# Setup of a 64-batch transformer kernel reordered: ids first, key products and bias split inside the first batch's tower

## What was changed

The ids and the constants get a semaphore of their own, and VectorE turns the ids and hands them over before it waits for the other loads. The key products move on TensorE from the setup to a place behind the scores of batch 0 and ahead of `chunks(0)`, into other PSUM banks; ScalarE copies them after its exponentials of batch 0. VectorE reads the bias products out of PSUM after its part of `chunks(0)` and splits them after `half_sums(0)`.

```diff
-            load(ids_rows[0:ids.shape[0], :], ids)
-            load(cst[:, :], consts)
+            sp.dma_start(ids_rows[0:ids.shape[0], :], ids).then_inc(ids_loaded, 16)
+            sp.dma_start(cst[:, :], consts).then_inc(ids_loaded, 16)
...
         def _(pe):
-            pe.wait_ge(loaded, 16 * LOADS)
...
-            pe.wait_ge(tensor_loaded, 4 * 16)
-            for four in range(2):
-                pe.wait_ge(setup_read, 5 + 2 * four)
+            def keys():
+                for four in range(2):
+                    for half in range(2):
+                        rows = slice(64 * half, 64 * half + 64)
+                        for n in range(4):
+                            mm = pe.matmul(ps_wide[four][:, 512 * half + n * EXPERTS:512 * half + (n + 1) * EXPERTS],
+                                           wq_rows[rows, 4 * four + n, :], key_rows[rows, 4 * four + n, :], start=True, stop=True)
+                        mm.then_inc(setup_keys, 1)
                 for half in range(2):
                     rows = slice(64 * half, 64 * half + 64)
-                    for n in range(4):
-                        mm = pe.matmul(ps_pair[half][:, n * EXPERTS:(n + 1) * EXPERTS], wq_rows[rows, 4 * four + n, :],
-                                       key_rows[rows, 4 * four + n, :], start=True, stop=True)
+                    pe.wait_ge(keys_taken, 2 * half + 2)
+                    for n in range(HEADS):
+                        mm = pe.matmul(ps_wide[half][0:3, n * EXPERTS:(n + 1) * EXPERTS], bq3[rows, n, :], key_rows[rows, n, :],
+                                       start=True, stop=True)
                     mm.then_inc(setup_keys, 1)
...
-            pe.wait_ge(setup_read, 9)
-            pe.wait_ge(key_bias_ready, 1)
+            pe.wait_ge(setup_read, 5)
+            pe.wait_ge(tensor_loaded, 4 * 16)
             pe.wait_ge(rots_loaded, 16 * HEADS)
             tail(-2, groups=False)
+            pe.wait_ge(abs_taken.sem, abs_taken.at(0, TILES))
+            keys()
             chunks(0)
+            pe.wait_ge(key_bias_taken, 1)
             attend(0)
             attention_out(0)
             second_ffn(0)
+            pe.wait_ge(key_bias_ready, 1)
             linear_attention(0)
...
             exponentials(0, range(EARLY_HEADS, HEADS))
+            keys()
             attention_out(0)
...
-            dve.wait_ge(loaded, 16 * LOADS)
+            dve.wait_ge(ids_loaded, 16 * 2)
...
             dve.tensor_copy(ids_rows[0:n_ids, :], ids_f[0:n_ids, :]).then_inc(ids_clamped, 1)
+            dve.wait_ge(setup_psum, 1)
+            dve.tensor_copy(ids_col[:, :], ps_tr[:, 0:P])
+            dve.drain()
+            dve.tensor_copy(ids_now[:, :], ids_col[:, 0:TILES]).then_inc(ids_ready.sem, 1)
+            dve.wait_ge(loaded, 16 * LOADS)
...
-            dve.wait_ge(setup_read, 9)
-            ids_ahead(0)
+            dve.wait_ge(setup_read, 5)
             tail(-2, groups=False, next_one=False, gathered_first=True)
             ids_ahead(1)
             thresholds(0, BITS_2)
             thresholds(0, BITS_3)
             chunks(0)
+            key_biases()
             for n in range(HEADS):
                 pick(0, n)
...
             half_sums(0)
+            split_key_biases()
             second_ffn(0)
```

More of the change, by code:

```diff
@@ L241, in halves_bank @@
             return (ps_wide[0][:, 0:512], ps_wide[0][:, 512:1024], ps_pair[0], ps_pair[1])[n % 4]
+        ids_loaded = sem("ids_loaded")
         loaded = sem("loaded")
@@ L255, in build @@
         setup_keys = sem("setup_keys")
+        keys_taken = sem("keys_taken")
+        key_bias_taken = sem("key_bias_taken")
         key_bias_ready = sem("key_bias_ready")
@@ L717, in _, with keys @@
             act.activation(bias_row[:, :], ps_pair[1][0:1, 0:3 * P], ACT.Copy).then_inc(setup_read, 1)
[L718 to L722, removed]
+            def keys():
+                for four in range(2):
+                    for half in range(2):
+                        act.wait_ge(setup_keys, 2 * four + half + 1)
+                        act.activation(key_x[:, 4 * four:4 * four + 4, half, :],
+                                       ps_wide[four][:, 512 * half:512 * half + 512].rearrange("p (n e) -> p n e", e=EXPERTS),
+                                       ACT.Copy).then_inc(keys_taken, 1)
             def turned(it, n, scale=None, bias=None):
@@ L923, in _ @@
             dve.sem_inc(setup_scaled, 1)
-            dve.wait_ge(setup_psum, 1)
-            dve.tensor_copy(ids_col[:, :], ps_tr[:, 0:P])
             dve.wait_ge(setup_psum, 6)
@@ L929, in _, with key_biases, split_key_biases @@
             dve.sem_inc(setup_read, 1)
[L932 to L940, removed]
+            def key_biases():
+                dve.wait_ge(setup_keys, 6)
+                for half in range(2):
+                    ins = dve.tensor_copy(key_bias_f[:, :, half, :], ps_wide[half][0:3, :].rearrange("p (n e) -> p n e", e=EXPERTS))
+                ins.then_inc(key_bias_taken, 1)
+                dve.drain()
+            def split_key_biases():
+                for part in range(2):
+                    step(dve.tensor_copy(key_bias[:, :, :, :], key_bias_f))
+                    step(dve.scalar_tensor_tensor(key_bias_f, key_bias[:, :, :, :], cst[0:3, C_PART + part:C_PART + part + 1], key_bias_f,
+                                                  ALU.mult, ALU.add))
+                dve.tensor_copy(key_bias[:, :, :, :], key_bias_f).then_inc(key_bias_ready, 1)
             def normalise(it, source, to):
```

## The program it belongs to

```python
h = emb[x] + pos[:, :x.shape[1], :]            # 64 x 256 ids; everything else follows from this
...
qh = q_tok @ Wq.T + bq                          # experts: 8 heads, two halves of 64
sub_scores = jnp.einsum('nhcf,hcef->nhce', qh.reshape(-1, H, 2, HALF), keys)
s, idx = jax.lax.top_k(sub_scores, K)           # then the best 8 pairs, their table rows, gelu, mix
```

## The kernel as it stood

| what | before |
|---|---|
| time, median of 3 | 10822.66 us (10792.94 to 10823.21) |
| the profiled execution's own time | 10794.76 us |
| its span | 10792.9 us |
| mean granted TensorE clock | 0.743 |
| VectorE, GpSimd, TensorE, ScalarE busy | 77%, 74%, 62%, 36% |
| chain that ended last, by engine | POOL 51%, DVE 19%, issue 19%, PE 8% |
| granted clock, 26 to 39 us | 1.00 |
| granted clock, 98 to 112 us | 0.50 |

### Profiler output for the unedited kernel

One profiled execution on the slowest core, in us unless ns is written; L12 is line 12 of the kernel. 1 busy time (PEld: TensorE's weight loads), 2 busy tenths in 40 slices (PEclk: granted clock), 3 DMA queues, 4 the chain that ended last, 5 costly groups with the idle time before them and its releaser, 6 DMA issues.

```text
span 10792.9 us, 168314 instructions
## 1 busy us (share of the span) xinstructions
PE 6693.8 (62%) x20046; PEld 3849.0 (36%) x20046; DVE 8321.7 (77%) x41127; ACT 3856.4 (36%) x10954; POOL 7977.6 (74%) x8205
## 2 busy tenths in 40 slices
PE   4666666666666666656666666666666666666663
PEld 3333333333333333333333333333333333333331
DVE  6787787787777877877877778778778787787783
ACT  1333333333333333333333333333333333333332
POOL 2777777777777777777777777777777777777777
PEclk7777777777777777777777777777777777777776
DMA  1333333333333333333333333333333333333333
GB/s 39 104 104 104 105 104 104 104 102 104 104 103 105 104 103 105 104 104 105 104 104 104 104 105 103 103 105 103 104 106 104 104 105 104 105 103 104 105 103 98
DMA packets 448034, 1103.28 MB, mean 102 GB/s; under 512 B 150127, under 2 KB 184238, under 8 KB 446958
## 3 DMA queue, kind: packets, MB, share of 16 engines
q0 software_dynamic: 393920, 1076.63, 34.9%
q1 hardware_dynamic: 53038, 17.77, 0.6%
HBM read 1085.34 MB, written 8.45 MB: 101 GB/s over the span
## 4 chain that ended last, share of the span: by engine, by line
POOL 51%; DVE 19%; issue 19%; PE 8%; DMA 2%; DVEq 1%; ACT 0%; POOLq 0%; SPq 0%; ACTq 0%; PEldq 0%
POOL ring L432 51%; DVE half_i L1120 5%; DVE half_s L1115 4%; PE ps_mix L643 3%; DMA ring<-table,x_index 2%; DVE expert L1159 2%; DVE best_p L1146 1%; DVE ring L1191 1%; DVE masked_v L1155 1%; DVE best_s L1140 1%; PE ps_pair L618 1%; PE ps_pair L621 1%; PE ps_wide L634 1%; PE ps_wide L524 1%; PE ps_wide L491 1%
## 5 line engine op out<-in xcount | busy, mean ns | idle before, releaser
L432 POOL DMA_INDIRECT ring<-table,x_index x8192 | 7969.4, 973 | 2699.1 <-issue 2465.1
L643 PE MATMUL ps_mix<-ring,cst 128*128 128x512 f32 x4096 | 2449.1, 757 | 805.5 <-ACT ring L798 805.5
L798 ACT ACTIVATE ring<-ring,value 128x128 f32<-128x128 f32 x8192 | 2452.3, 387 | 550.8 <-DVE value L1198 550.8
L1191 DVE SCALAR_TENSOR_TENSOR ring<-ring,x_expert 128x128 f32<-128x128 f32 x8192 | 1838.8, 286 | 1008.4 <-DMA ring<-table,x_index 1003.7
L643 PEld LDWEIGHTS ps_mix<-ring,cst 128*128 128x128 f32 x4096 | 989.2, 250 | 2060.3 <-issue 1166.3
L565 PE MATMUL ps_wide<-masked_v,weights 128*128 128x272 f32 x4096 | 1006.3, 400 | 27.5 <-DVE picked L1063 23.5
L485 PE MATMUL ps_tr<-cst,xhat 128*128 128x128 f32 x512 | 150.1, 389 | 1311.9 <-DVE xhat L953 1311.9
L565 PEld LDWEIGHTS ps_wide<-masked_v,weights 128*128 128x128 f32 x4096 | 759.0, 190 | 290.6 <-DVE picked L1063 117.7
L1191 DVE DVE_READ_ACCUMULATOR ring<-ring,x_expert 128x1 f32 x8192 | 662.2, 81 | 0.0
L1067 DVE TENSOR_REDUCE hashed<-picked 128x136 f32<-128x544 f32 x512 | 548.3, 1071 | 47.1 <-issue 0.4
L485 PEld LDWEIGHTS ps_tr<-cst,xhat 128*128 128x128 f32 x512 | 68.7, 180 | 1443.1 <-DVE xhat L953 1416.7
(11 more groups left out here) (209 smaller groups left out, 10300.7 us busy)
## 6 DMA issues: line engine op xcount, KB each, us to landing
emb_rows<-emb SPq DMA_DIRECT2D x15872, 0.5 KB
ring<-table,x_index POOLq DMA_INDIRECT x8192, 3.0
out<-out_rows SPq DMA_DIRECT2D x128, 64.0 KB
w_sb<-w POOLq DMA_DIRECT2D x2, 512.0 KB, 6.3
b_row<-ids_safe SPq DMA_DIRECT2D x62, 1.0 KB
ring<-wq POOLq DMA_DIRECT2D x1, 512.0 KB, 8.0
ring<-keysT POOLq DMA_DIRECT2D x1, 512.0 KB, 8.7
ring<-wblk SPq DMA_DIRECT2D x1, 256.0 KB
```

The lines of the kernel that those rows point to most:

```text
L432: pool.indirect_dma_start(out=ring[:, g % RING, s, :, :].rearrange("p a d -> p (a d)"), out_offset=None, in_=table, in_offset=bass.Indirec ...
L643: mm = pe.matmul(ps_mix[:, :, :], ident, ring[:, g % RING, 4 * n:4 * n + 4, 1, :], start=(first and n == 0), stop=(g % (GROUPS // TILES) = ...
L798: ins = act.activation(ring[:, g % RING, s, 1, :], ring[:, g % RING, s, 1, :], ACT.Copy, scale=value[:, g % RING, s:s + 1])
L1191: ins = dve.scalar_tensor_tensor(row, row, 1.0, x_expert[:, t, :], ALU.mult, ALU.mult, accum_out=dot[:, g % 2, s:s + 1])
```

## On the chip

Change in run time: +0.42%.

| what | before | after |
|---|---|---|
| time, median of 6 runs each | 10822.93 us (10792.94 to 10829.76) | 10867.73 us (10856.45 to 10870.66) |
| ratio to before, 95% interval | | 1.0042 [1.003, 1.0053] |
| span of the profiled execution | 10792.9 us | 10868.3 us |
| first gather of expert rows starts at | 202.60 us | 186.44 us |
| from there to the end of the span | 10590.3 us | 10681.9 us |

The kernel became slower by 0.42%, and the time was expected between 10770 and 10820 us. The last two rows split the result for the two profiled executions: the setup and first tower gained 16.2 us, near the 15 that were forecast, and what comes after them, whose source the change does not touch, lost 91.6.

A forecast was written before the change was run, and what follows sets the result against it. From the first expert gather at about 203 us the GpSimd queue was taken to set the pace (51% of the chain). A 30 us gain less 15 given back took 15 off the median: 10807 us, range 10770 to 10820.

The forecast's parts named there:

- the 15 that were forecast: Setup and first batch's tower: 30 us gained less 15 given back leaves 15 us, 0.14%.
- an untouched loop to a gain that arrives at the end undiminished: From the first expert gather, about 203 us, the loop is untouched, so the first 203 us's gain or loss arrives whole.
- The tower's start: First batch: with the ids handed over first, the tower starts at about 26 us instead of 56.05, gaining 30 us.
- The key products: Moved behind batch 0's scores: 13.1 us of products into a slot of 4.9 us, so 8.2 us fall on the path.
- The two copies and the lost head start: Between VectorE's masks and the attention products: bias copies 2.3 us, lost head start about 2 us, 4.3 in all.
- The split: Key-bias split of 8.7 us put into VectorE's 6.3 us wait from 148.25 us: 2.4 us left over.
- The strongest way to slower: Key products at TensorE clock 0.50 between 98 and 112 us: 26 us, 21 on the path; about 10825 us.

## Afterwards

### Why the prediction was wrong

The main cause of the measured outcome is the position of VectorE's loop in its program. The changed setup has two VectorE instructions more ahead of the loop, a drain and a wait. Two empty drains added to the kernel before, with nothing else of the change, made it 0.62% slower; the changed kernel with two instructions taken out again was 0.16% faster than the kernel before, not 0.42% slower.

The step that failed is the one from an untouched loop to a gain that arrives at the end undiminished. The loop's source was untouched, and so were its instructions and their order; where they lie was not, and the GpSimd gathers that set the pace were not of a fixed length. A stall is here an idle time of about 0.4 us on VectorE in which nothing is waited for that the profile shows. Counted in the traces from VectorE's first instruction as 0, the stalls that come once a batch fall, in the loop's first pass, on instructions number 831, 1087 or 1343 (within one), 256 apart, in all six kernels that were traced. One is not seen where a wait covers it: in the changed kernel number 1087 follows a wait of 1.74 us for TensorE in the batch that was read. In the kernel before, the loop began so that one of the three was seen per batch, ahead of the statistics of `h2`. Two instructions later, two others were seen, ahead of a threshold step and of the embedding's `xhat`. Adding 256 instructions instead of two put the stalls back on the old instructions and the time back to a ratio of 0.9992 [0.9983, 1.0002].

The Trainium skill says on its page "Runtime: NRT & Kernel Launch", section "Instruction fetch mechanics", that an engine's instructions come in blocks of 256, and that crossing a block's end costs little, "mostly hidden". The spacing in this trace agrees; "mostly hidden" does not hold for one or two of three crossings a batch here, each of which adds 0.30 to 0.38 us to the usual gap of about 0.08.

How the stalls grow: they add only some 25 us of idle time to VectorE (27.2 and 24.8 us came, 26.9 went). What carries the loss to the end is GpSimd. Between the two profiled executions its gathers took 66.5 us more (981 ns on average instead of 973) and its waits for the row numbers at the end of each batch 23.6 more, together 90.1 of the 91.6. The execution with 256 drains added, which has the stalls of the kernel before and is nearer its median, is a fairer comparison: 38.1 and 16.3 of 54.0. A gather that meets a VectorE operation on two SBUF operands is held until about 0.8 us after it, and a VectorE that is 0.35 us later in its batch holds other gathers, some of them for longer. The two operations that mark the chosen rows show it: where they had held two gathers for 1.51 and 1.26 us, they let one pass and hold the next for 2.22. But that pair is only about 26 us, and the second such pair of a batch gives some 15 back. Counted over the traces of the kernel before and the changed one, as time beyond 0.945 us, gathers lost 114 us instead of 103 behind the marking operations, 50 instead of 18 behind `picked<-hashed,inv_sum`, 44 instead of 21 behind `rot_hit<-rot_abs,rot_max`, and 16 instead of 32 behind `masked_v<-v_one,seen`. With two instructions taken out of the changed kernel the gathers fell to 974 ns. Of the two new stalls, the one at the threshold step by itself is no dearer than the one that it replaces: with one VectorE instruction fewer ahead of the loop it is the only one left that comes in every batch, and the changed kernel took 0.9973 of the time before. The one at `xhat` was not run alone.

The terms of the sum came out near. The tower's start was forecast to gain 30 us and gained 30.4. The key products were to cost 8.2 us on the path; the chunk products came 5.9 later, since the products ran without the waits for copies that they had in the setup (11.1 us instead of 13.1). The two copies and the lost head start were put at 4.3; from the first mask operation to the first product taken out of PSUM it is 12.35 us instead of 7.76, so 4.6. The split was to leave 2.4 us over and left 2.4. These leave 17.5 us; 16.2 came at the first gather, against a forecast net of 15, and the 1.3 us between lie elsewhere in the tower. At an equal position in the program the whole kernel gained 0.16%, against 0.14% forecast, which is in part luck: its first gather came 20.3 us earlier, some 2.9 of them from a TensorE clock that rose there and not in the changed kernel.

The strongest way to slower that was named was that the key products would run at half the clock in their new place and take 26 us instead of 13.1. They met a granted clock of 0.50 there (76 to 88 us) and took 11.1: the 32 bias products among them took 6.09 us, just as in the setup before. They had run at that pace there too, and the 1.00 that the profile shows for that stretch rests on no clock record.

### What to carry to other kernels

Before a timing difference of less than a per cent in a kernel with a device loop is put down to an edit, count the instructions that each engine has ahead of the loop, and compare where the "issue" idle time stands in a batch: stalls that move to other instructions of unchanged code tell of a shifted program. Padding the kernel before with empty drains, by the shift and by 256, told the two effects apart here in one run each. It may also be a way to place the stalls under waits once everything else is done; no run here tried that.

### What was not expected of the hardware

- One instruction ahead of the loop is worth more than a rewritten setup: the changed kernel took 1.0042 of the time before, with one VectorE instruction fewer 0.9973, with two fewer 0.9984.
- A gather issued by GpSimd that starts within a `tensor_tensor` of VectorE on two SBUF operands ends about 0.82 us after that operation: so did 406 of the 437 that started within the two marking operations, in the traces of the kernel before and the changed one. The other 31 started in the operation's first 0.03 us and took the usual 0.95 us; the longest held took 2.2. The 418 gathers of the kernel before that started within `picked<-ps_wide,own`, which has one operand in PSUM, took 0.95 us on average. The Trainium skill's page "SBUF — State Buffer", section "Who interferes with whom", says that a VectorE instruction with two SBUF inputs contends with a GpSimd instruction that reads SBUF. The trace agrees, if the gather counts as such a reader: its row numbers (`x_index`) lie in SBUF. The same section names `tensor_tensor` as an operation that did not stall a DMA in a probe; for these gathers it does.
- A granted clock of 1.00 at the start of a profile need not be a measured one. The trace of the kernel before has no clock record ahead of 67.8 us, and the profile shows 1.00 there (2.4 GHz); but the 32 bias products took 6.09 us in that stretch, exactly as between 76 and 88 us of the changed kernel, where 0.50 (1.2 GHz) is on record. With the loop put back in place they took 3.22 us, at a granted clock of 1.00 (80.9 to 84.2 us, 0.50 up to there); from that kernel's timeline:

```profile
80.94 3.22 PE L478 MATMUL ps_wide<-ring,bq 64*3 64x128 f32 x32
```

  Those 2.9 us, and not the order of the work, are most of the 4.1 by which its first gather comes earlier (182.30 against 186.44 us). TensorE ran the scores and the key products just before in both kernels; why the clock rose in one at 80.9 us and in the other only at 102.0 stays open.
